# Starting a convolution's later units two loop iterations earlier, six per iteration in place of eight

## The chip, the cores and the metric

The kernel runs on one core of a Trainium2 chip. The metric is device time in microseconds (us) of one execution; three runs were timed, and the median counts. Engines work through instruction queues of their own, each in order, and wait for one another by semaphores: TensorE (PE in the profile, PEld for its weight loads) multiplies matrices, VectorE (DVE), ScalarE (ACT) and GpSimd (POOL) do the element-wise work and reductions, SyncE (SP) issues the transfers.

## The reference

x is 16 batches of 128 x 256, ctx (the context) the same, mask 16 x 1 x 256. Four blocks follow one another, each added to x:

```python
# block 1: a long convolution of an outer product, for each of 16 heads of 8 rows
kv  = einsum('bhil,bhjl->bijhl', k, v)                 # k = v = ctx
y   = irfft(rfft(kv, 512) * rfft(ssm_kernel, 512))[..., :256]
out = einsum('bijhl,bhil->bjhl', y + kv * D, layernorm(x))
x = x + out
# block 2: feed-forward with quantised weights and activations, 256 -> 1024 -> 256
x = x + bit_linear(silu(bit_linear(xn, gate)) * bit_linear(xn, val), out_w)   # xn = layernorm(x)
# block 3: masked attention of 16 heads of 8, queries from layernorm(x), keys and values from ctx
# block 4: logits over 512 genes, the best 32, softmax, two small products, tanh, product with rms-norm(x)
```

## The kernel before, in words

The convolution is done as a product with a Toeplitz matrix, in 64 **units**: unit u is head u % 16 of quarter u // 16, a quarter being four batches. A unit has four steps on three engines. POOL's `products(u)` (L891) forms the outer product kv of one head for four batches, into one of two buffers. TensorE's `convolve(u)` (L275) multiplies it with the head's Toeplitz matrix into one of two PSUM banks. VectorE's `apply_query(u)` (L1369) multiplies the bank by the normalised x into `prod`, and `sum_terms(u)` (L1376) reduces that into yT. By the two buffers `products(u)` waits for the convolution of unit u - 2, and by the two banks `convolve(u)` waits for `apply_query(u - 2)`.

The 16 units of the first quarter are done in a prologue. Then comes a software pipeline over the 16 batches. Each engine has a loop over m, with its steps in an order written out by hand; the argument of a step, such as m - 2, is the batch that it works on, and a step outside 0 to 15 does nothing. The 48 later units are placed among these steps by

```python
def later_convolve(m, j):
    u = H + PER * m + j
    if m >= 0 and u < UNITS:
        convolve(u)
```

and its likes `later_products`, `later_query` and `later_sum`. With PER = 8 and the argument m - 2, iterations 2 to 7 of TensorE's loop hold eight units each, and iterations 0 and 1 none. VectorE holds units 0 to 2 of an iteration in its own iteration of that number and the others at the start of the next.

The steps around them: `transpose_y(m)` (L369) brings the convolution's result of batch m into batch layout and waits until the units of its quarter are summed. `first_sum` (L1431) adds x, `gather_x1` and `moments_x1` (L1417, L1421) take its mean and variance, POOL's `normalise_x1` (L915 to L920) normalises it, at the end of POOL's iteration. `largest_x`, `quantum_x` and `scale_x` (L1451, L1458, L1464) find the quantisation scale, POOL's `scale_parts` (L952 to L960) and `quantise_x` (L942) use it, and `transpose_xq` (L379, L380) transposes the result. The feed-forward of batch b is `gate` and `value` in two halves each (L384, L385; `gate(b, 0)` starts iteration b + 2, after `maxima`), ScalarE's `tanh_gate` (L1177) and `copy_value` (L1185), VectorE's `open_gate` (L1472), POOL's `gate_times_value` (L968), VectorE's `largest_hidden` (L1481) to `scale_hidden` (L1500), ScalarE's `quantise_hidden` (L1193), `transpose_hidden` (L411, at the end of the iteration), ScalarE's copies (L1201) and `ffn_product` (L423) in the next iteration; `second_sum` (L1510) adds it, and `normalise_x2` closes POOL's iteration. One PSUM bank, X5, passes through gate, hidden and product, so that `gate` of the next batch waits for the copy at L1201.

Attention joins later: `project_qk` (L434, L435) from iteration 5, POOL's three-way split of q and k into bf16 parts (`split_qk`, L39 to L45) from its iteration 5, `maxima` (L463 and VectorE's L1543) from iteration 7, `scores` (L479) with ScalarE's exponentials (L1228) and `values` (L492) from iteration 8; the fourth block's steps from iteration 10 on. The banks that `scores` uses are those of the convolution, so the first scores wait until all 64 units have been read. Transposed weights are made at the prologue's end and in iterations 1 and 2 (`weights_T`, L294; `projection_weights`, L307 and L310, which waits for ScalarE's copies at L1130; `choice_weights`, L319).

Of the kernel before, what the change touches and what calls it, by code (L numbers as in the profile page):

```python
# [29 lines left out]
NEG = 1000000.0  # L30
GONE = -1.0e30
TOPK = 32
PER = 8
GAMMA_AT = 7


# [11 lines left out]
def build(nc, a, out):  # L48
# [27 lines left out]
    with ExitStack() as ctx:  # L76
# [169 lines left out]
        def _(pe):  # L246
# [300 lines left out]
            for m in range(B + 11):  # L547
                maxima(m - 7, 0)
                transpose_maxima(m - 8)
                gate(m - 2, 0)  # L550
                logits_product(m - 10)
                maxima(m - 7, 1)
                value(m - 2, 0)
                later_convolve(m - 2, 0)
                transpose_y(m)
                later_convolve(m - 2, 1)
                gate(m - 2, 1)
                scores(m - 8, 0)
                later_convolve(m - 2, 2)
                out_weights(m - 1)  # L560
                value(m - 2, 1)
                maxima(m - 7, 2)
                transpose_weights(m - 11)
                scores(m - 8, 1)
                later_convolve(m - 2, 3)
                project_qk(m - 5)
                projection_weights(m - 1)
                maxima(m - 7, 3)
                scores(m - 8, 2)
                transpose_xq(m - 1)  # L570
                later_convolve(m - 2, 4)
                values(m - 8, 0)
                scores(m - 8, 3)
                maxima(m - 7, 4)
                expressed(m - 11)
                scores(m - 8, 4)
                values(m - 8, 1)
                later_convolve(m - 2, 5)
                maxima(m - 7, 5)
                scores(m - 8, 5)  # L580
                down_up(m - 11)
                ffn_product(m - 3)
                scores(m - 8, 6)
                maxima(m - 7, 6)
                choice_weights(m - 2)
                later_convolve(m - 2, 6)
                values(m - 8, 2)
                scores(m - 8, 7)
                maxima(m - 7, 7)
                later_convolve(m - 2, 7)  # L590
# [222 lines left out]
        def _(pool):  # L813
# [235 lines left out]

            for m in range(B + 12):  # L1050
                final_sum(m - 12)
                later_products(m - 2, 0)
                add_output_bias(m - 2)
                later_products(m - 2, 1)
                scale_parts(m - 1)
                later_products(m - 2, 2)
                chosen_weights(m - 11)
                later_products(m - 2, 3)
                output_scale(m - 3)
                quantise_x(m - 1)  # L1060
                later_products(m - 2, 4)
                gate_times_value(m - 2, 0)
                later_products(m - 2, 5)
                gate_times_value(m - 2, 1)
                later_products(m - 2, 6)
                later_products(m - 2, 7)
                split_qk(m - 5)
                mask_context(m - 4)
                add_attention(m - 9)
                normalise_x1(m)  # L1070
# [255 lines left out]
        def _(dve):  # L1326
# [52 lines left out]
            def later_query(m, j):  # L1379
                u = H + PER * m + j  # L1380
                if m >= 0 and u < UNITS:
                    apply_query(u)

            def later_sum(m, j):
                u = H + PER * m + j
                if m >= 0 and u < UNITS:
                    sum_terms(u)
# [229 lines left out]
                    s("x7_free"), 1)  # L1617

            for m in range(B + 12):
                later_sum(m - 3, 2)  # L1620
                later_query(m - 3, 3)
                bias_and_mask_qk(m - 6)
                later_sum(m - 3, 3)
                maxima(m - 8, 3)
                later_query(m - 3, 4)
                top_next(m - 11, 1)
                inverse_weight_sum(m - 12)
                maxima(m - 8, 4)
                later_sum(m - 3, 4)
                top_strike(m - 11, 1)  # L1630
                largest_hidden(m - 3)
                later_query(m - 3, 5)
# [6 lines left out]
                later_sum(m - 3, 5)  # L1639
                maxima(m - 8, 6)  # L1640
                moments_x3(m - 10)
                second_sum(m - 4)
                later_query(m - 3, 6)
                top_bias(m - 11)
                down_times_up(m - 12)
                gather_x2(m - 4)
                maxima(m - 8, 7)
                moments_x2(m - 4)
                later_sum(m - 3, 6)
                top_strike(m - 11, 2)  # L1650
                later_query(m - 3, 7)
                largest_x(m - 1)
                top_next(m - 11, 3)
                quantum_x(m - 1)
                maxima(m - 7, 0)
                scale_x(m - 1)
                later_sum(m - 3, 7)
                top_strike(m - 11, 3)
                open_gate(m - 2, 0)
                later_query(m - 2, 0)  # L1660
                maxima(m - 7, 1)
                top_first(m - 10)
                later_sum(m - 2, 0)
                first_sum(m)
                later_query(m - 2, 1)
                top_strike(m - 10, 0)
                gather_x1(m)
                later_sum(m - 2, 1)
# [5 lines left out]
                later_query(m - 2, 2)  # L1674

# [27 lines left out]
```

## Time and profile before

| what | value |
|---|---|
| median of 3 runs | 609.87 us |
| lowest, highest | 608.46, 612.29 us |
| profiled execution: time | 611.78 us |
| profiled execution: span | 609.8 us |
| busy in the span: PE, DVE, ACT, POOL | 487.1, 453.0, 344.7, 399.9 us |
| mean granted TensorE clock | 0.911 |

The span is the time from the first to the last instruction of the profiled execution; its time has a little more around it. Busy time is the sum of instructions' durations; register, semaphore and DMA-issuing instructions are not in it. The granted clock is the share of full speed that TensorE was given; its two levels are 1.2 and 2.4 GHz. A row of busy times holds a stretch of the span, its length, the busy us (and instructions) of PE, PEld, DVE, ACT and POOL, the granted clock, the busy share of the DMA engines and their GB/s. In timelines "[1.09 <-POOL kv L891]" behind an instruction says that its engine was idle for 1.09 us before it, and that POOL's line 891, which writes kv, ended that wait. Tile names are those of the memory first allotted, so one name can stand for several things: ctx_all and w_raw hold x1 and the hidden values, w_int the q and k parts and the maxima.

### The profile page before, as it was taken

To read this page: it belongs to the slowest core of one execution; us is meant where nothing else is said; L and a number is where in the kernel's file an instruction comes from. 1 tells how busy PE (TensorE), PEld (TensorE's weight loads), DVE (VectorE), ACT (ScalarE), POOL (GpSimd) and SP (SyncE) were. 2 spreads that over 40 slices of the span, in tenths; PEclk is the share of its full clock that TensorE was granted. 3 is DMA by queue.
4 is the path that set the end of the run, shared out by engine and by line. 5 is a ranking of instruction groups with operands and counts; after the bars stand their busy time and mean duration, and the time that the engine had idled before them with its cause. 6 is when DMAs were issued, how large, how long until landed. Compare 5 with 4: busy or idle time off the path is not lost.

```text
span 609.8 us, 11293 instructions
## 1 busy us (share of the span) xinstructions
PE 487.1 (80%) x3617; PEld 285.3 (47%) x3633; DVE 453.0 (74%) x885; ACT 344.7 (57%) x578; POOL 399.9 (66%) x711
## 2 busy tenths in 40 slices
PE   1576779988878877989889889889788788787463
PEld 1465657766655543444454444444444343333121
DVE  4564659987669977789889899898787777864341
ACT  1246724323121576778877888888665676667221
POOL 6688479999887867667788878867554551342221
PEclk9878879999789998989999999999889997978855
DMA  6950120001542257366465554563573555210100
GB/s 210 371 113 6 29 53 27 14 14 34 103 101 36 71 79 140 92 105 135 96 101 129 115 105 117 103 117 96 85 156 100 100 106 135 44 22 29 46 9 17
DMA packets 92175, 54.29 MB, mean 89 GB/s; under 512 B 14851, under 2 KB 91844, under 8 KB 92118
## 3 DMA queue, kind: packets, MB, share of 16 engines
q1 hardware_dynamic: 92118, 53.58, 40.1%
q8 instruction: 29, 0.48, 0.4%
q14 instruction: 28, 0.23, 0.1%
HBM read 35.64 MB, written 17.42 MB: 87 GB/s over the span
## 4 chain that ended last, share of the span: by engine, by line
PE 25%; issue 24%; POOL 23%; POOLq 14%; DVE 7%; ACT 5%; SPq 1%; DMA 0%; DVEq 0%; ACTq 0%
PE pair L275 6%; POOL kv L891 4%; PE bank L492 4%; POOLq L919 3%; DVE w_int L1543 3%; POOL w_raw L968 3%; POOLq L917 3%; POOLq L42 3%; POOL yT L848 2%; ACT cT L1228 2%; POOL w_int L45 2%; PE pair L463 2%; PE bank L384 2%; POOL toep L1032 2%; POOLq L40 2%
## 5 line engine op out<-in xcount | busy, mean ns | idle before, releaser
L1543 DVE TENSOR_REDUCE w_int<-pair 128x4 f32<-128x1024 f32 x128 | 155.2, 1213 | 44.1 <-PE pair L463 43.7
L1228 ACT ACTIVATE cT<-pair 128x1024 f32<-128x1024 f32 x128 | 130.9, 1023 | 35.0 <-PE pair L479 32.5
L275 PE MATMUL pair<-kv,toep 128*128 128x256 f32 x384 | 106.8, 425 | 20.7 <-POOL kv L891 13.8
L275 PEld LDWEIGHTS pair<-kv,toep 128*128 128x128 f32 x384 | 78.5, 214 | 38.5 <-POOL kv L891 14.8
L891 POOL TENSOR_TENSOR kv<-cT 128x512 f32<-128x512 f32 x64 | 66.0, 1038 | 19.5 <-PE pair L275 13.2
L492 PE MATMUL bank<-cT,v_aug 128*32 128x256 f32 x1024 | 74.1, 410 | 0.0
L479 PE MATMUL pair<-w_raw,KS 57*128 57x256 bf16 x512 | 51.4, 280 | 27.9 <-ACT cT L1228 18.7
L1369 DVE TENSOR_TENSOR prod<-pair,qT 128x512 f32<-128x512 f32 x64 | 43.8, 684 | 33.3 <-PE pair L275 32.9
L463 PE MATMUL pair<-KS,w_raw 54*128 54x256 bf16 x512 | 51.2, 279 | 11.2 <-DVE w_int L1543 10.7
L479 PEld LDWEIGHTS pair<-w_raw,KS 57*128 57x128 bf16 x512 | 16.8, 96 | 64.8 <-ACT cT L1228 43.3
L1177 ACT ACTIVATE w_raw<-bank,st 128x512 f32<-128x512 f32 x32 | 22.0, 687 | 40.3 <-PE bank L385 40.2
L968 POOL TENSOR_TENSOR w_raw<-w_raw 128x512 f32<-128x512 f32 x32 | 40.6, 1271 | 6.3 <-ACT w_raw L1185 5.2
L1376 DVE TENSOR_REDUCE yT<-prod 128x64 f32<-128x512 f32 x64 | 43.4, 678 | 1.2
L1193 ACT ACTIVATE w_raw<-w_raw,st 128x512 f32<-128x512 f32 x32 | 21.3, 714 | 40.3 <-DVE st L1500 40.3
L1595 DVE MATCH_REPLACE8 toep<-best,toep 128x512 f32<-128x512 f32 x64 | 43.2, 675 | 0.0
L492 PEld LDWEIGHTS bank<-cT,v_aug 128*32 128x32 f32 x1024 | 28.1, 114 | 26.2 <-issue 15.4
L1032 POOL TENSOR_TENSOR toep<-toep 128x512 f32<-128x512 f32 x16 | 20.3, 1268 | 29.9 <-ACT best_e L1265 29.9
L384 PE MATMUL bank<-wgvT,ctx_all 128*128 128x512 bf16 x112 | 36.0, 392 | 4.8 <-ACT ctx_all L1201 1.9
L463 PEld LDWEIGHTS pair<-KS,w_raw 54*128 54x128 bf16 x512 | 17.5, 95 | 47.5 <-DVE w_int L1543 25.8
L521 PE MATMUL bank<-wcT,qT 128*128 128x512 f32 x64 | 34.9, 672 | 0.5 <-ACT qT L1242 0.5
L1602 DVE MAX8 best<-toep 128x8 f32<-128x512 f32 x48 | 32.8, 684 | 0.5
L918 POOL TENSOR_TENSOR st<-st,half_neg 128x1 f32<-128x1 f32 x48 | 26.6, 554 | 7.9 <-issue 1.3
(168 smaller groups left out, 987.9 us busy)
## 6 DMA issues: line engine op xcount, KB each, us to landing
w_raw<-scr_q SPq DMA_DIRECT2D x32, 192.0 KB
KS<-scr_k SPq DMA_DIRECT2D x32, 192.0 KB
scr_q<-w_int SPq DMA_DIRECT2D x16, 192.0 KB, 2.4
scr_k<-w_int SPq DMA_DIRECT2D x16, 192.0 KB, 2.6
scr_o<-qT SPq DMA_DIRECT2D x64, 36.0 KB
yT<-in_x SPq DMA_DIRECT2D x4, 512.0 KB, 7.3
ctx_all<-in_ctx SPq DMA_DIRECT2D x4, 512.0 KB, 7.7
x_b<-in_x SPq DMA_DIRECT2D x16, 128.0 KB, 5.4
```

The costliest lines, as they stand in the source:

```text
L275: mm = pe.matmul(bank[:, lh * n:(lh + 1) * n], toep[:, h, (lh - sh) * P:(lh - sh + 1) * P], rhs[:, sh, :], start=(sh == 0), stop=(sh == lh))
L384: pe.matmul(bank[:], xqT[:, k, :], wgvT[:, k, at:at + 512], start=(k == 0), stop=False)
L463: mm = pe.matmul(M[:, at:at + L], QS[b % 3][rows, g, th * P:(th + 1) * P], KS[b % 3][rows, g, :], start=True, stop=True)
L479: mm = pe.matmul(SC[:, at:at + L], KS[b % 3][rows, g, sh * P:(sh + 1) * P], QS[b % 3][rows, g, :], start=True, stop=True)
L492: mm = pe.matmul(O[32 * jj:32 * jj + 32, 0:L], v_aug[b % 2][:, sh, 4 * q + jj, :], probs[(2 * q + jj // 2) % 4][:, jj % 2, sh * L:(sh + 1) ...
L891: pool.tensor_tensor(kv[u % 2][:], ch.unsqueeze(3).broadcast_to(shape), ch.unsqueeze(2).broadcast_to(shape), ALU.mult).then_inc(s("kv_read ...
L968: pool.tensor_tensor(h, h, val[half], ALU.mult).then_inc(s("hid_ready"), 1)
L1228: act.activation(probs[g % 4].rearrange("p j l -> p (j l)"), SC[:], ACT.Exp).then_inc(s("scores_free"), 1)
L1369: dve.tensor_tensor(prod[u % 2][:], banks[2 + u % 2][:].rearrange("p (r j i) -> p r j i", j=HD, i=HD), qh.unsqueeze(2).broadcast_to([P, KL ...
L1376: dve.tensor_reduce(yT[:, q].rearrange("p s b c -> p (s b) c")[:, :, heads], prod[u % 2][:], AX.X, ALU.add).then_inc(s("terms_summed"), 1)
L1543: dve.tensor_reduce(neg_max[:, :, 2 * g:2 * g + 2].rearrange("p t j -> p j t"), M[:].rearrange("p (j t s) -> p j t s", t=KL, s=L), AX.X, A ...
L1595: dve.match_replace(left, best[:, 8 * r:8 * r + 8], logits[b % 2] if r == 0 else left, GONE).then_inc(s("best_struck"), 1)
```

## The change

PER goes from 8 to 6, and the later units' steps are called with m in place of m - 2 (on VectorE, m - 1 in place of m - 3). So iterations 0 to 7 hold six units each. The calls for the sixth and seventh of eight go away; the others keep their places among the other steps. What a unit does, its buffers and its waits stay the same.

```diff
-PER = 8
+PER = 6
...
# TensorE's loop
-                later_convolve(m - 2, 0)
+                later_convolve(m, 0)
                 transpose_y(m)
-                later_convolve(m - 2, 1)
+                later_convolve(m, 1)
                 gate(m - 2, 1)
...
                 choice_weights(m - 2)
-                later_convolve(m - 2, 6)
                 values(m - 8, 2)
                 scores(m - 8, 7)
                 maxima(m - 7, 7)
-                later_convolve(m - 2, 7)
                 transpose_hidden(m - 2)
...
# POOL's loop
-                later_products(m - 2, 4)
+                later_products(m, 4)
                 gate_times_value(m - 2, 0)
-                later_products(m - 2, 5)
+                later_products(m, 5)
                 gate_times_value(m - 2, 1)
-                later_products(m - 2, 6)
-                later_products(m - 2, 7)
                 split_qk(m - 5)
...
# VectorE's loop
-                later_sum(m - 3, 2)
-                later_query(m - 3, 3)
+                later_sum(m - 1, 2)
+                later_query(m - 1, 3)
                 bias_and_mask_qk(m - 6)
...
                 second_sum(m - 4)
-                later_query(m - 3, 6)
                 top_bias(m - 11)
...
                 moments_x2(m - 4)
-                later_sum(m - 3, 6)
                 top_strike(m - 11, 2)
-                later_query(m - 3, 7)
                 largest_x(m - 1)
...
                 scale_x(m - 1)
-                later_sum(m - 3, 7)
                 top_strike(m - 11, 3)
                 open_gate(m - 2, 0)
-                later_query(m - 2, 0)
+                later_query(m, 0)
...
-                later_sum(m - 2, 0)
+                later_sum(m, 0)
                 first_sum(m)
...
```

## Rows read from the trace of the kernel before

**Rows 1.** Busy time (PE, PEld, DVE, ACT, POOL, clock), iterations 0-1, then 2 to 7.

```profile
72.50:81.10 8.60, 3.45 (x34) 2.53 (x32) 2.72 (x9) 3.95 (x7) 4.74 (x16) 0.82 0.32 77
81.10:98.80 17.70, 17.26 (x80) 13.28 (x81) 14.05 (x28) 6.21 (x13) 15.75 (x25) 0.89 0.08 23
98.80:114.70 15.90, 15.44 (x80) 12.11 (x81) 14.61 (x30) 6.54 (x13) 14.71 (x24) 1.00 0.08 27
114.70:130.60 15.90, 15.44 (x80) 12.11 (x81) 15.21 (x32) 5.49 (x11) 14.38 (x25) 1.00 0.14 26
130.60:149.70 19.10, 17.03 (x85) 12.77 (x86) 16.16 (x34) 5.56 (x11) 17.78 (x26) 1.00 0.00 0
149.70:174.30 24.60, 20.04 (x96) 15.49 (x97) 16.94 (x35) 6.07 (x12) 21.10 (x34) 0.86 0.43 85
174.30:205.10 30.80, 24.11 (x127) 16.22 (x128) 25.22 (x44) 6.07 (x12) 23.03 (x42) 0.89 0.36 68
```

**Rows 2.** Timeline, iterations 0 to 2: TensorE, VectorE, POOL (start, us).

```profile
73.75 1.06 PE L294 MATMUL pair<-ident,w_int 128*128 128x128 bf16 x16
...
76.48 0.52 PE L307 MATMUL pair<-ident,small_raw 128*128 128x128 f32 x3 [1.67 <-ACT woT L1130]
...
79.20 0.69 PE L379 MATMUL bank<-ident,ctx_all 128*128 128x128 f32 x2 [1.76 <-POOL ctx_all L942]
...
83.24 2.28 PE L275 MATMUL pair<-kv,toep 128*128 128x256 f32 x6
...
76.08 0.42 DVE L1451 TENSOR_REDUCE st<-ctx_all 128x1 f32<-128x256 f32 x1 [2.04 <-POOL ctx_all L920]
...
74.14 0.19 POOL L915 TENSOR_SCALAR st<-st 128x1 f32<-128x1 f32 x1 [6.59 <-DVE st L1421]
...
78.66 0.48 POOL L942 TENSOR_SCALAR ctx_all<-ctx_all,st 128x256 f32<-128x256 f32 x1
```

**Rows 3.** Chain of waits, iteration 3 (start, us, what).

```profile
107.02 2.75 PE pair L275 x12
```

**Rows 4.** Timeline of iteration 3: TensorE, POOL, VectorE, ScalarE.

```profile
98.81 0.38 PE L384 MATMUL bank<-wgvT,ctx_all 128*128 128x512 bf16 x1 [0.45 <-ACT ctx_all L1201]
...
113.15 1.09 PE L411 MATMUL bank<-ident,w_raw 128*128 128x128 f32 x8
...
114.72 0.38 PE L384 MATMUL bank<-wgvT,ctx_all 128*128 128x512 bf16 x1 [0.48 <-ACT ctx_all L1201]
...
108.12 1.27 POOL L968 TENSOR_TENSOR w_raw<-w_raw 128x512 f32<-128x512 f32 x1
...
109.74 1.21 DVE L1481 TENSOR_REDUCE st<-w_raw 128x1 f32<-128x1024 f32 x1
...
112.15 1.33 ACT L1193 ACTIVATE w_raw<-w_raw,st 128x512 f32<-128x512 f32 x2 [4.46 <-DVE st L1500]
```

**Rows 5.** Timeline, end of iteration 4 to 6: POOL, then TensorE.

```profile
131.88 1.04 POOL L891 TENSOR_TENSOR kv<-cT 128x512 f32<-128x512 f32 x1
...
143.42 1.04 POOL L891 TENSOR_TENSOR kv<-cT 128x512 f32<-128x512 f32 x1
...
144.70 1.04 POOL L891 TENSOR_TENSOR kv<-cT 128x512 f32<-128x512 f32 x1 [0.24 <-PE pair L275]
...
154.23 1.04 POOL L891 TENSOR_TENSOR kv<-cT 128x512 f32<-128x512 f32 x1
...
132.97 1.56 PE L275 MATMUL pair<-kv,toep 128*128 128x256 f32 x6 [1.09 <-POOL kv L891]
...
155.32 2.93 PE L275 MATMUL pair<-kv,toep 128*128 128x256 f32 x6 [4.40 <-POOL kv L891]
```

**Rows 6.** Timeline of iteration 7: TensorE, then VectorE.

```profile
177.86 0.61 PE L463 MATMUL pair<-KS,w_raw 54*128 54x256 bf16 x4 [2.97 <-DVE w_int L1543]
...
182.46 0.69 DVE L1369 TENSOR_TENSOR prod<-pair,qT 128x512 f32<-128x512 f32 x1 [3.41 <-PE pair L275]
...
200.97 0.68 DVE L1369 TENSOR_TENSOR prod<-pair,qT 128x512 f32<-128x512 f32 x1
```

More of the change, by code:

```diff
@@ L553, in _ @@
                 value(m - 2, 0)
-                later_convolve(m - 2, 0)
+                later_convolve(m, 0)
                 transpose_y(m)
-                later_convolve(m - 2, 1)
+                later_convolve(m, 1)
                 gate(m - 2, 1)
                 scores(m - 8, 0)
-                later_convolve(m - 2, 2)
+                later_convolve(m, 2)
                 out_weights(m - 1)
@@ L564, in _ @@
                 scores(m - 8, 1)
-                later_convolve(m - 2, 3)
+                later_convolve(m, 3)
                 project_qk(m - 5)
@@ L570, in _ @@
                 transpose_xq(m - 1)
-                later_convolve(m - 2, 4)
+                later_convolve(m, 4)
                 values(m - 8, 0)
@@ L577, in _ @@
                 values(m - 8, 1)
-                later_convolve(m - 2, 5)
+                later_convolve(m, 5)
                 maxima(m - 7, 5)
@@ L1051, in _ @@
                 final_sum(m - 12)
-                later_products(m - 2, 0)
+                later_products(m, 0)
                 add_output_bias(m - 2)
-                later_products(m - 2, 1)
+                later_products(m, 1)
                 scale_parts(m - 1)
-                later_products(m - 2, 2)
+                later_products(m, 2)
                 chosen_weights(m - 11)
-                later_products(m - 2, 3)
+                later_products(m, 3)
                 output_scale(m - 3)
                 quantise_x(m - 1)
-                later_products(m - 2, 4)
+                later_products(m, 4)
                 gate_times_value(m - 2, 0)
-                later_products(m - 2, 5)
+                later_products(m, 5)
                 gate_times_value(m - 2, 1)
-                later_products(m - 2, 6)
-                later_products(m - 2, 7)
                 split_qk(m - 5)
@@ L1619, in _ @@
             for m in range(B + 12):
-                later_sum(m - 3, 2)
-                later_query(m - 3, 3)
+                later_sum(m - 1, 2)
+                later_query(m - 1, 3)
                 bias_and_mask_qk(m - 6)
-                later_sum(m - 3, 3)
+                later_sum(m - 1, 3)
                 maxima(m - 8, 3)
-                later_query(m - 3, 4)
+                later_query(m - 1, 4)
                 top_next(m - 11, 1)
@@ L1628, in _ @@
                 maxima(m - 8, 4)
-                later_sum(m - 3, 4)
+                later_sum(m - 1, 4)
                 top_strike(m - 11, 1)
                 largest_hidden(m - 3)
-                later_query(m - 3, 5)
+                later_query(m - 1, 5)
                 quantum_hidden(m - 3)
@@ L1638, in _ @@
                 gather_x3(m - 10)
-                later_sum(m - 3, 5)
+                later_sum(m - 1, 5)
                 maxima(m - 8, 6)
@@ L1656, in _ @@
                 scale_x(m - 1)
-                later_sum(m - 3, 7)
                 top_strike(m - 11, 3)
                 open_gate(m - 2, 0)
-                later_query(m - 2, 0)
+                later_query(m, 0)
                 maxima(m - 7, 1)
                 top_first(m - 10)
-                later_sum(m - 2, 0)
+                later_sum(m, 0)
                 first_sum(m)
-                later_query(m - 2, 1)
+                later_query(m, 1)
                 top_strike(m - 10, 0)
                 gather_x1(m)
-                later_sum(m - 2, 1)
+                later_sum(m, 1)
                 open_gate(m - 2, 1)
@@ L1673, in _ @@
                 mask_denominators(m - 9)
-                later_query(m - 2, 2)
+                later_query(m, 2)
 _IN = dict(x="x", ctx_2048="ctx", mask_Bx1x2048_fk1="mask", L0_xattn_ssm_kernel="ssm", L0_xattn_D="d",
```

## The prediction

> **What bounds the kernel now.** I read the busy time of the engines in windows cut at the start of each batch's gate product, because that product is where the feed-forward chain of one batch hands over to the next [rows 1]. The reader is to see two kinds of stretch. The 8.6 us from 72.5 to 81.1 (the loop's iterations 0 and 1) are nearly empty: TensorE is busy 3.45 us, VectorE 2.72, GpSimd 4.74. In the stretches of iterations 2 to 4 (17.7, 15.9, 15.9 us) TensorE, VectorE and GpSimd are all above 79%, and TensorE is at 97%. So the change takes work from where everything is full to where everything is idle, and by busy time it looks like a plain gain. What decides is which chain runs through each stretch, so next I read the timeline of the first two iterations [rows 2], the chain of waits in iteration 3 [rows 3] and the four engines' timelines there [rows 4], then POOL and TensorE in iterations 4 to 6 [rows 5], and VectorE in iteration 7 [rows 6].
>
> **Price of a unit.** One unit is six fp32 matmul instructions, 2.75/2 = 1.37 us of TensorE [rows 3], one product of 1.04 us on POOL [rows 5] and a multiply of 0.69 us [rows 6] with a reduction of about the same size on VectorE. The same 48 units run before and after; no DMA and no wait is new. Only their place in three in-order queues differs.
>
> **Iterations 0 and 1: a loss of 12.4 us.** Here the first batch walks alone through a chain: y transposed, x1 normalised on POOL (74.14 to 76.0), reduced on VectorE at 76.08, scaled and quantised on POOL to 78.66 + 0.48 = 79.14, transposed at 79.20, first gate product at 81.1 [rows 1, 2]. The idle time is this chain's latency, and the new units stand in front of its steps in the same queues. I replay it:
> - TensorE starts six units at 72.5: with some 0.3 for the y transposes (the two of x1 at 79.20 took 0.69, at the lower clock) they end at 72.5 + 0.3 + 6 x 1.37 = 81.0.
> - POOL has the six products in front of the normalisation. The operand has two buffers, so the sixth product waits for the fourth unit: 72.5 + 0.3 + 4 x 1.37 = 78.3, plus 1.04 is 79.3. The normalisation takes 1.9 as now and ends at 81.2 (76.0 now).
> - VectorE must sum the sixth unit before it reduces x1: about 82.3. From there to the quantised x1 took 79.14 - 76.08 = 3.06, and two more products now lie in between: 82.3 + 3.06 + 2.08 = 87.4. The last two products end at 89.5.
> - TensorE meanwhile does four units of iteration 1, the output weights' transposes (1.06) and, after a wait of 1.67 for ScalarE, the small ones (0.52 and as much again) [rows 2]. The transposes of x1 come at about 90.8, two units follow, and the gate product starts at 93.5, that is 12.4 late.
>
> Ends: if TensorE never waited, twelve units (16.4) and 2.8 us of transposes end at 91.7, a loss of 10.6. The loss at the other end is the second rival below.
>
> **Iteration 2: a gain of 1.8.** It takes 17.7 us against 15.9 for the next [rows 1]. Its first unit took 2.28 us [rows 2], against 1.37 for a unit at full rate, and the granted clock is 0.82 before and 0.89 in it: TensorE had idled, and this is 1.2 GHz in place of 2.4. With the units in front of it TensorE no longer idles, so it should run as iteration 3, 15.9. The 0.35 of the next part is not booked here: the second batch's scale now comes after the last unit of iteration 1 on VectorE, and POOL's third product waits for it.
>
> **Iterations 3 and 4: a gain of 0.35 each, not 2.7.** This is the main choice. TensorE is the chain of waits from gate to gate [rows 3], and two units less are 2.75 us. But the units removed are the last two of eight, just ahead of the hidden transposes. Behind them the feed-forward chain arrives almost at the same time: the gate product starts at 98.81; the second half of gate times value runs on POOL from 108.12 to 109.39; VectorE's maximum starts at 109.74; ScalarE quantises from 112.15, the first half to 112.82; and TensorE comes to the hidden transposes at 113.15 [rows 4]. Without the two units TensorE waits for ScalarE until 112.82, so the next gate moves from 114.72 by 0.33. What stands earlier in that chain (three units ahead of POOL's fifth product, which stands ahead of gate times value) is not touched. VectorE and POOL get about 2 us of slack that nobody uses.
>
> **Iterations 5 and 6: a gain of 2.25 each.** From iteration 4's end POOL is late: TensorE waits 1.09 us for a product at 132.97 and 4.40 at 155.32 [rows 5]. The new work there is the three-way split of q and k, which sits behind the eighth product. POOL runs from the product at 131.88 to the one at 154.23 with almost no gap, so what is taken out of it comes off: the seventh at 143.42 and the eighth, up to 144.70 + 1.04, are 2.3 us less a few hundredths. I take 2.25 for both iterations. What is next behind POOL is the gate chain: 15.55, and at most the 1.6 us by which TensorE's work grows there (17.03 against 15.44 [rows 1]), is 17.2, against a POOL period of 22.35 - 2.25 = 20.1; so the gain holds.
>
> **Iteration 7: a gain of 1.8.** Its first unit is slow too (VectorE waits 3.41 for it at 182.46, TensorE had waited 2.97 at 177.86 [rows 6]). With POOL less late the gate product arrives about when the first maxima do, TensorE's gap shrinks to under 1.1, and 1.09 left the clock at 2.4 (1.56 for the unit at 132.97 [rows 5]); I book 1.2. In iteration 6 the gap shrinks only from 4.40 to about 2.2. That lies between 1.09 (full rate after it) and 2.97 (half rate), nearer to the second, so I book nothing; at full rate it would give 1.1 more. From there VectorE is busy without a gap, and four instructions of two units leave it. Only one of them, at 200.97, stands ahead of the last maximum of batch 0, from which the split, the maximum rows and the first scores follow. So 0.6 is passed on; 2.4 if all four count.
>
> The Trainium skill (TensorE: Matmul & The Clock Gate, section Why this matters for your kernels) asks for no long idle gaps between bursts of matmuls, since the clock falls to half after them. The rows agree (2.93 us for a unit after 4.40 of idle, 1.56 after 1.09); applied to both gaps it would take the sum 1.1 lower.
>
> **The sum.** 12.4 - 1.8 - 0.35 - 0.35 - 2.25 - 2.25 - 1.8 = +3.6 us. After iteration 8 the program is the same, and its chain (exponentials, value products, maxima) starts that much later and ends that much later. The profiled execution has a span of 609.8 and a time of 611.78, 1.98 around it; it would be 615.4. The median of three is 609.87, 1.9 below the profiled one, and the measurement is a median, so I forecast 609.87 + 3.6 = 613.5. A measurement of this kernel tells about 1% (6 us) from no change: the forecast is "no change", on its slow side.
>
> **Rivals.**
> 1. The middle iterations give back all that TensorE loses. For it: 97% busy in 98.8 to 130.6, and a chain that names only TensorE [rows 1, 3]. Against it: the 0.33 us between ScalarE's end and the transposes [rows 4]. Iterations 2 to 4 would gain 2.75 each more or less in full, 7.2 us more than I book: 606.3, and 604.5 with the least loss in front. It decides if the hidden transposes follow the sixth unit without a wait. The Trainium skill (Perfetto Trace Analysis, section Optimization Strategy) says that regimes in which different engines are the contended one may gain by being interleaved; by that rule this rival is the expected case, and no row here yet bears it out.
> 2. Slower: TensorE runs the first twelve units at 1.2 GHz. For it: the stretch's granted clock of 0.82 and the 2.28 us unit that follows [rows 1, 2]. Each unit then costs 0.9 more, 10.9, less some 2.5 of waiting that it hides: 613.5 + 8.4 = 621.9. It is over +1% from about five slow units on. Against it: the clock fell behind idle time, which now is filled.
> 3. The units do not really start early, because some wait holds them (the transposed quarters, the weights' copies): then all is as before, 609.9. The quarters are copied well before 72.5, so this is unlikely.
>
> **How the numbers follow.** Forecast 0.68, first rival 0.13, second 0.14, third 0.05. The low end takes the least front loss (-1.8), the 1.8 more that VectorE may pass on and the 1.1 of clock: 608.8, less 1.4 for the scatter of the runs (608.46 to 612.29) 607.4; I put it at 606, so that the first rival's 606.3 is in. The high end has no clock gained in iterations 2 and 7 (+2.7) and 2 of scatter: 618.5. Faster by over 1% (under 603.8) needs the first rival, the least loss and a fast draw: 0.08. Slower by over 1% is the second rival and the forecast's upper tail: 0.20. The rest, 0.72, is within 1%.
>
> **What would show it.** The first gate product near 93.5; gate-to-gate distances of 15.5 to 15.9 in iterations 2 to 4, with TensorE idle ahead of the hidden transposes and ScalarE's quantisation named; TensorE's wait for a product in iteration 6 down to about 2; the first scores product 2 to 5 us later than now. It is wrong if the gate comes before 91 or after 96, or if gate-to-gate in iterations 3 and 4 falls below 15.

## The result and the profile after

The changed kernel takes 617.63 us, the median of 4 runs (612.29 to 618.33), against 609.34 for 4 runs of the kernel before (608.46 to 612.29). The ratio is 1.0108, 95% interval 1.0061 to 1.0154: about 1% slower, at the edge of what a measurement of this kernel tells from no change, and inside the forecast's range, some 3 to 4 us above the forecast itself. (Here and below a time is the median of all runs, while a ratio leaves out runs counted as slow, those more than 1.5% above the quickest of the same kernel.) The profiled execution took 617.44 us with a span of 615.3, against 611.78 and 609.8.

The busy time of the changed kernel in windows cut at the same instruction as in [rows 1], the first gate product of each batch; the columns are those of [rows 1].

```profile
73.75:95.31 21.56, 19.11 (x106) 15.34 (x103) 16.20 (x31) 3.94 (x7) 15.92 (x26) 1.00 0.12 31
95.31:112.06 16.75, 14.10 (x71) 10.71 (x69) 14.24 (x30) 5.90 (x12) 14.79 (x27) 0.94 0.10 25
112.06:129.18 17.12, 14.61 (x71) 10.81 (x70) 13.10 (x27) 6.69 (x12) 12.14 (x19) 0.90 0.10 23
129.18:146.26 17.08, 14.57 (x70) 10.80 (x69) 13.09 (x27) 5.65 (x10) 13.13 (x25) 0.90 0.13 24
146.26:163.75 17.49, 14.62 (x74) 10.94 (x74) 13.21 (x26) 5.71 (x11) 15.35 (x25) 0.96 0.07 19
163.75:185.50 21.75, 17.02 (x86) 12.93 (x86) 14.33 (x30) 6.16 (x12) 19.02 (x32) 0.92 0.52 107
185.50:212.51 27.01, 20.76 (x117) 13.29 (x115) 22.68 (x40) 6.19 (x12) 19.78 (x36) 0.94 0.33 56
```

Stretch by stretch against [rows 1]: the front takes 21.56 in place of 8.2 (+13.4), iteration 2 takes 16.75 in place of 17.9 (-1.1), iterations 3 and 4 take 17.12 and 17.08 in place of 15.9 (**+1.2 each**), iterations 5 to 7 take 17.49, 21.75 and 27.01 in place of 19.1, 24.6 and 30.8 (-1.6, -2.9, -3.8). The sum is +6.4. (The loop also started 1.25 us later in this execution, in code that the change doesn't touch; in the profiled executions of the kernels below it lies between 72.5 and 74.8.)

The 8.2 and 17.9 are not the 8.60 and 17.7 of [rows 1]. A half of a gate is two products at L384 and one at L385 behind them, but in the trace of the kernel before the first product of every batch's gate is not recorded, so that [rows 1] is cut at the second one. The first batch's gate there, and in e6 below, a kernel that like it has no unit in front (its lines from there on are one further down):

```profile
81.10 0.63 PE L384 MATMUL bank<-wgvT,ctx_all 128*128 128x512 bf16 x1 [1.11 <-ACT ctx_all L1171]
...
80.75 1.01 PE L385 MATMUL bank<-wgvT,ctx_all 128*128 128x512 bf16 x2 [0.73 <-ACT ctx_all L1171]
```

The first of the two starts 0.38 ahead of the second in e6 (and 0.22 to 0.24 ahead in later batches, at the full rate). By an estimate from these distances the front of the kernel before took 8.2 us, as in e6 (8.22) and e2 (8.21), and its iteration 2 took 17.9.

The odd rows are the third and the fourth. TensorE, VectorE and POOL all work less there than in iterations 3 and 4 before (14.6 us of TensorE against 15.44), and the stretch got longer; and the granted clock is 0.90 where it was 1.00. The timeline of TensorE in the changed kernel shows the place, at the end of iterations 3 to 5:

```profile
123.83 1.04 PE L423 MATMUL bank<-woT,ctx_all 128*128 128x256 bf16 x8
127.37 1.97 PE L411 MATMUL bank<-ident,w_raw 128*128 128x128 f32 x8 [2.51 <-DVE ctx_all L1506]
129.18 1.04 PE L384 MATMUL bank<-wgvT,ctx_all 128*128 128x512 bf16 x2
...
144.46 1.97 PE L411 MATMUL bank<-ident,w_raw 128*128 128x128 f32 x8 [2.51 <-DVE ctx_all L1506]
...
162.41 1.09 PE L411 MATMUL bank<-ident,w_raw 128*128 128x128 f32 x8 [2.62 <-DVE ctx_all L1506]
```

Two things are to be seen. Where the two units stood, TensorE is idle for 2.5 us, and then the hidden transposes take 1.97 in place of 1.09 [rows 4] and a pair of gate products 1.04 in place of about 0.6: TensorE is at 1.2 GHz for some microseconds, on the feed-forward chain itself. And what ends the idle time is not ScalarE, as the forecast had it, but VectorE's line 1506, the second sum, which reads the bank that the transposes are to write. (The third idle time, 2.62 us long, left the clock at the full rate; so it doesn't fall every time.)

The Trainium skill (Perfetto Trace Analysis, section Optimization Strategy) reads a gap that repeats on the engine that should be full as a possible sign of too little room for the next tile, PSUM included. The trace agrees: 2.5 to 2.6 us at the end of each of the iterations 3 to 6, ended by the instruction that empties a bank. The last experiment shows how little that room is worth here.

### The profile page after: what moved, and what is told of

The parts are those of the page before. It is cut to its first block, busy times and chain, and to the rows that moved or that the text cites. A ratio compares the mean times of both kernels' runs of the same rounds, so it can differ in the third digit from the quotient of the medians.

```text
span 615.3 us, 11309 instructions
## 1 busy us (share of the span) xinstructions
PE 487.9 (79%) x3633; PEld 283.5 (46%) x3633; DVE 454.4 (74%) x885; ACT 345.2 (56%) x578; POOL 400.0 (65%) x711
## 4 chain that ended last, share of the span: by engine, by line
PE 23%; issue 23%; POOL 23%; POOLq 16%; DVE 8%; ACT 5%; DMA 1%; SPq 1%; DVEq 0%; ACTq 0%
PE pair L275 6%; POOL kv L889 4%; PE bank L492 4%; POOLq L917 3%; POOLq L42 3%; POOLq L915 3%; POOL w_raw L966 3%; POOL yT L846 2%; POOL w_int L45 2%; DVE w_int L1539 2%; PE bank L384 2%; POOL toep L1030 2%; POOLq L44 2%; POOLq L40 2%; PE pair L463 2%
## 5 line engine op out<-in xcount | busy, mean ns | idle before, releaser
L275 PE MATMUL pair<-kv,toep 128*128 128x256 f32 x384 | 104.1, 416 | 21.0 <-POOL kv L889 13.5
L275 PEld LDWEIGHTS pair<-kv,toep 128*128 128x128 f32 x384 | 75.8, 207 | 38.6 <-POOL kv L889 16.2
L889 POOL TENSOR_TENSOR kv<-cT 128x512 f32<-128x512 f32 x64 | 66.1, 1038 | 28.1 <-PE pair L275 21.8
L384 PE MATMUL bank<-wgvT,ctx_all 128*128 128x512 bf16 x128 | 40.1, 396 | 0.3 <-ACT ctx_all L1197 0.3
L1038 POOL TENSOR_TENSOR toep<-qT 128x256 f32<-128x256 f32 x16 | 11.6, 726 | 33.5 <-ACT qT L1283 33.2
```

The costliest lines, as they stand in the source:

```text
L275: mm = pe.matmul(bank[:, lh * n:(lh + 1) * n], toep[:, h, (lh - sh) * P:(lh - sh + 1) * P], rhs[:, sh, :], start=(sh == 0), stop=(sh == lh))
L384: pe.matmul(bank[:], xqT[:, k, :], wgvT[:, k, at:at + 512], start=(k == 0), stop=False)
L889: pool.tensor_tensor(kv[u % 2][:], ch.unsqueeze(3).broadcast_to(shape), ch.unsqueeze(2).broadcast_to(shape), ALU.mult).then_inc(s("kv_read ...
```

## The experiments

Two theories. **Clock on the chain**: the middle iterations gave back nothing because they were never TensorE's, and they lost 1.2 us each because the idle time behind the sixth unit lets the clock fall. **Rival, load**: the loss there comes from the moved units themselves (order of the queues, POOL and VectorE arriving later), and the clock is only a sign of it. Then it is asked what each part of the move costs or gives: front, middle, end.

Kernels with another distribution than the two given take the list of the kernel before, with its eight places in an iteration, and a table that says which places of which iteration hold a unit:

```diff
-PER = 8
+SLOTS = (...)
...
+    UNIT_AT = dict(zip(((m, j) for m, js in enumerate(SLOTS) for j in js), range(H, UNITS)))
...
-                u = H + PER * m + j
-                if m >= 0 and u < UNITS:
-                    convolve(u)
+                if (m + 2, j) in UNIT_AT:
+                    convolve(UNIT_AT[m + 2, j])
```

and the same for the product, the query and the sum. In the cuts below `eight` and `six` stand for the lists (0, ..., 7) and (0, ..., 5); the two kernels that leave units out have also a list of the units that are left. The distances between the first gate products, in us, from their starts in the trace of each kernel (the first column from the loop's start, which is the start of the y transposes or, in the changed order, of the unit ahead of them); the last column is the sum against the corrected row of the kernel before:

```
                      units in iterations 0-7   front    2      3      4      5      6      7     sum
before, as recorded   0 0 8 8 8 8 8 8            8.60  17.71  15.91  15.92  19.04  24.62  30.78
before, corrected     0 0 8 8 8 8 8 8            8.2   17.9   15.9   15.9   19.0   24.6   30.8
after                 6 6 6 6 6 6 6 6           21.56  16.75  17.12  17.08  17.49  21.75  27.01  +6.4
after, again (e5)     6 6 6 6 6 6 6 6           21.57  16.29  15.92  17.31  18.52  22.11  26.78  +6.2
e1_filler             6 6 6 6 6 6 6 6           21.57  16.30  15.92  15.92  17.07  21.01  27.17  +2.6
e2_middle (12 out)    0 0 6 6 6 6 6 6            8.21  17.85  17.60  17.38  18.54  22.13  26.77  -3.9
e3_front              6 6 8 8 8 8 4 0           21.57  16.38  15.91  15.92  19.03  23.08  18.89  -1.6
e4_spread             2 2 8 8 8 6 6 8           12.20  15.93  15.91  15.91  19.04  21.75  27.09  -4.5
e6_late (4 out)       0 0 8 8 8 6 6 8            8.22  18.53  15.92  15.92  19.03  21.75  26.82  -6.1
e7_tuned              2 2 8 8 8 6 6 8            9.42  17.79  15.91  15.92  19.03  20.98  27.09  -6.2
e8_eight              2 6 8 8 8 6 6 4           16.12  16.37  15.91  15.92  19.49  22.05  25.81  -0.7
e9_sum_first          6 6 6 6 6 6 6 6           21.55  16.30  15.74  15.75  17.05  21.08  27.25  +2.4
```

**e1_filler: the idle time filled.** The changed kernel, and in iterations 2 to 6 five products on TensorE that nobody reads, where the two units stood.

```diff
                 choice_weights(m - 2)
+                if 2 <= m <= 6:
+                    for n in range(5):
+                        pe.matmul(O[:, 0:L], ident[:], toep[:, n, :], start=True, stop=True)
```

> The changed kernel with five fp32 products of 128 x 256 that nobody reads, on TensorE in iterations 2 to 6, where the seventh and eighth unit stood. Theory (the emptied place lets TensorE idle 2.4 us ahead of the hidden transposes, and the granted clock then falls while it is on the feed-forward chain): the transposes at L411 go from 1.94-1.97 us back to 1.09, gate to gate in iterations 2 to 4 from 16.8-17.1 to 15.6-15.9, and the time falls by 3 to 5 us to about 613. Rival (those iterations grew because the move delayed a step on VectorE, POOL or ScalarE): the fillers change nothing or cost up to 1 us each, 617 to 620.

Measured: 612.64 (12 runs), ratio to before 1.005, interval 1.0018 to 1.0083. TensorE in its trace, end of iteration 4 (line 588 is the filler):

```profile
123.85 2.32 PE L588 MATMUL bank<-toep,ident 128*128 128x256 f32 x10
126.52 1.09 PE L411 MATMUL bank<-ident,w_raw 128*128 128x128 f32 x8 [0.34 <-DVE ctx_all L1509]
127.86 0.39 PE L384 MATMUL bank<-wgvT,ctx_all 128*128 128x512 bf16 x1 [0.25 <-ACT ctx_all L1200]
```

and its windows of iterations 3 and 4:

```profile
111.94:127.86 15.92, 15.32 (x79) 11.75 (x80) 13.09 (x27) 6.61 (x13) 12.05 (x20) 1.00 0.08 26
127.86:143.78 15.92, 15.32 (x80) 11.76 (x80) 13.10 (x28) 5.50 (x11) 13.17 (x25) 1.00 0.13 25
```

More work on TensorE makes the iterations shorter: 15.92 twice, clock 1.00, transposes 1.09. The clock theory is shown, the load theory falls, since POOL's and VectorE's queues are those of the changed kernel. But 15.92 is also exactly the distance with eight units: the chain has its own length. The filler gives TensorE nearly the load of the two units (15.32 us against 15.44), so that this run alone doesn't show that the load is without effect; e5 has the case, an iteration with six units and nothing in their place that took 15.92 as well.

**e5_again: the changed kernel a second time**, with no edit, to see how much of its loss comes back.

> The changed kernel once more, beside the others on the same chip. Theory: 1.006 to 1.015 of the kernel before, and in its trace the emptied places of iterations 2 to 4 show TensorE idle for 2.4 to 2.5 us and the hidden transposes at 1.9 us in some or all of them; runs that are quick are those with a higher mean granted clock. Rival (the first four timings were an unlucky draw): 0.995 to 1.005.

Measured: 617.77 (6 runs, 611.77 to 621.61), ratio 1.0103, interval 1.0045 to 1.0161. TensorE's hidden transposes in this execution:

```profile
110.14 1.18 PE L411 MATMUL bank<-ident,w_raw 128*128 128x128 f32 x8 [2.37 <-ACT w_raw L1189]
126.03 1.25 PE L411 MATMUL bank<-ident,w_raw 128*128 128x128 f32 x8 [2.50 <-DVE ctx_all L1506]
143.35 1.49 PE L411 MATMUL bank<-ident,w_raw 128*128 128x128 f32 x8 [2.51 <-DVE ctx_all L1506]
161.40 1.97 PE L411 MATMUL bank<-ident,w_raw 128*128 128x128 f32 x8 [2.61 <-DVE ctx_all L1506]
```

The window of iteration 3:

```profile
111.46:127.38 15.92, 13.32 (x70) 9.94 (x70) 13.09 (x27) 6.61 (x13) 11.99 (x20) 0.98 0.09 25
```

The same idle times as in the first execution, to 0.02 us, and another outcome: the one at the end of iteration 2 left the clock at the full rate, those of iterations 3 and 4 let it fall only while the transposes ran (1.25 and 1.49 us), so that the loss falls into the next stretch, and that of iteration 5 let it fall at once (1.97, against 1.09 in the first execution). Iteration 3 therefore took 15.92 with 13.32 us of TensorE's work, and iteration 5 18.52 against 17.49. So whether such an idle time costs anything, and which step pays, changes from execution to execution. In the four runs of the first comparison the shortest, 612.29, had a granted clock of 0.931, and the other three, 617.4 to 618.3, had 0.917 to 0.920.

**e2_middle: only the middle's part.** The kernel before with six units in each of iterations 2 to 7 and none in front; the 12 units of the two last places are left out, so that it computes less of the convolution.

```diff
+SLOTS = ((), (), (0, 1, 2, 3, 4, 5), (0, 1, 2, 3, 4, 5), ...)
```

> Left out: twelve of the 48 later units (the seventh and eighth of each iteration 2 to 7); nothing is added to iterations 0 and 1. It is the change's second half alone. Theory (what leaves the middle is worth little, and the loss comes from iterations 0 and 1): gate to gate in iterations 2 to 4 grows by about 1 us each, iterations 5 and 6 shrink by about 4 each, 7 stays, so about 605, and the changed kernel's 617 is 12 to 13 above it. Rival (TensorE bounds the middle and gives back what it loses): 12 x 1.37 = 16 us less, about 593.

Measured: 602.8 (12 runs), ratio 0.9846, interval 0.9806 to 0.9886, 9.4 us less than before. Had each of iterations 2 to 4 given back all of TensorE's 2.75 beside what the later ones give, it would have been 593. Its trace, of a run of 607.5 and so one of its longer ones, has the loss of the middle without a single unit in front: iteration 2 takes 17.85 as before, 3 and 4 take 1.7 and 1.5 more, behind the idle times of the changed kernel:

```profile
117.06 1.13 PE L412 MATMUL bank<-ident,w_raw 128*128 128x128 f32 x8 [2.50 <-DVE ctx_all L1508]
118.41 1.03 PE L385 MATMUL bank<-wgvT,ctx_all 128*128 128x512 bf16 x2 [0.22 <-ACT ctx_all L1201]
```

So the move of units to the front isn't needed for it, the emptied places are enough. What this kernel gives back comes from iterations 5 to 7: 0.5, 2.5 and 4.0. My expectation, about 4 in each of 5 and 6 and nothing in 7, had their sum about right and the places wrong.

**e3_front: the twelve early units, the middle as before.** Eight units stay in each of iterations 2 to 5; four are left for iteration 6, none for 7.

```diff
+SLOTS = ((0, 1, 2, 3, 4, 5), (0, 1, 2, 3, 4, 5), eight, eight, eight, eight, (0, 1, 2, 3), ())
```

> Six units in iterations 0 and 1 as in the change, but eight in iterations 2 to 5, four in iteration 6, none in 7: the first half of the change, with the middle left full. Theory (the first batch's chain waits behind the twelve units, 12 to 13 us; the rest of the early iterations goes as before): first gate at about 95, gate to gate 15.9 in iterations 2 to 4, iteration 6 some 5 us shorter, about 615. Rival (the twelve units cost little in front and the change loses in the emptied middle): about 605.

Measured: 607.43 (6 runs, 599.47 to 616.7), ratio 0.9874, interval 0.9803 to 0.9944. My expectation of 615 missed. The front costs the same 21.57, and iterations 3 and 4 keep their 15.91 and 15.92 with eight units at full rate; that part held. What I had wrong is the end: without units, iteration 7 takes 18.89 in place of 30.78. By the distances the kernel is 1.6 us ahead of the one before at the last gate product; the ratio says 3 to 12 us. But the ratio is that of its three quickest runs alone: all six average 607.8, 2.5 less than the average of the kernel before. What lies behind the last gate product is taken up below.

**e4_spread: units taken only where they are late, put where they fit.** Two in each of iterations 0 and 1, six in 5 and 6, eight elsewhere.

```diff
+SLOTS = ((2, 3), (0, 1), eight, eight, eight, six, six, eight)
```

> Two units in iterations 0 and 1 each, in places behind the y transposes, eight in 2 to 4, six in 5 and 6, eight in 7. Theory (the first two iterations have idle time for about four units and no more, only iterations 5 and 6, where POOL is late, gain from fewer units): the first gate at most 1.5 us late, 15.9 from gate to gate in 2 to 4, 4 us less in each of 5 and 6: about 602. Rival (what POOL gives back in 5 and 6 is lost again to the next bound, VectorE's maxima in 7): 609 to 611.

Measured: 603.65 (12 runs), ratio 0.990, interval 0.9864 to 0.9936: faster than both kernels, by about 1% than the one before. TensorE in its front and in iterations 5 and 6:

```profile
74.23 0.39 PE L369 MATMUL bank<-ident,yT 128*128 128x128 f32 x2
74.46 2.75 PE L276 MATMUL pair<-kv,toep 128*128 128x256 f32 x12
78.82 1.56 PE L276 MATMUL pair<-kv,toep 128*128 128x256 f32 x6 [1.61 <-POOL kv L891]
...
86.43 0.59 PE L384 MATMUL bank<-wgvT,ctx_all 128*128 128x512 bf16 x2 [0.73 <-ACT ctx_all L1170]
...
151.88 1.09 PE L411 MATMUL bank<-ident,w_raw 128*128 128x128 f32 x8 [2.61 <-DVE ctx_all L1507]
...
156.81 2.43 PE L276 MATMUL pair<-kv,toep 128*128 128x256 f32 x6 [2.12 <-POOL kv L891]
```

Four units in front cost 4.0 us, and iteration 2 gives 1.9 of it back, at the full rate from its first instruction (15.93 against 17.9): the forecast's term for iteration 2, here at its full size. The 2.12 of idle ahead of the unit at 156.81 did cost it the clock (2.43 for a unit), as the forecast had chosen for iteration 6.

**e6_late: only the end's part.** The kernel before without the two last units of iterations 5 and 6; these four units are left out.

```diff
+SLOTS = ((), (), eight, eight, eight, six, six, eight)
```

> Left out: four of the 48 later units (the seventh and eighth of iterations 5 and 6); all else as before the change. Theory (only there does POOL hold up the loop): about 2 us per unit, 7 to 8 us less, 602 to 603; the kernel with four units in front, 603.65, then paid 1 to 2 us for them. Rival (the gain in the spread kernel came from the clock and not from POOL): 1.0 us per unit or less, 606 to 610.

Measured: 601.17 (6 runs), ratio 0.9855, interval 0.9806 to 0.9903. Iterations 5, 6 and 7 give 0.0, 2.9 and 4.0 us. Iteration 7 has its eight units still and gives 4.0, so its gain is not that of its own missing units. All of it lies ahead of VectorE's first multiply in the iteration: from the gate product to there it is 4.3 us here and 8.4 before (the multiplies start at 176.20 and, [rows 6], at 182.46), and from there to the next gate product 22.5 and 22.4. In that place TensorE waits 0.70 for the first maxima in place of 2.97, and keeps its clock (1.00 for the iteration, 0.89 before); and since iteration 5 gives nothing here and in e4, where iteration 4 has eight units, the 1.6 of the changed kernel there goes with the two units taken out of iteration 4.

**e7_tuned: the spread of e4 with the four early units placed engine by engine** behind the first batch's steps, and the filler of e1 in iterations 5 and 6 (not in the cut).

```diff
+SLOTS_PE = ((2, 3), (3, 4), eight, eight, eight, six, six, eight)
+SLOTS_POOL = ((2, 3), (0, 1), ...)
+SLOTS_DVE = ((2, 3), (0, 2), ...)
```

> The spread kernel with the two units of iteration 1 placed by engine: on TensorE behind the weights' and x1's transposes, on VectorE the second behind the moments of x1, on POOL as before; and five products of 128 x 256 that nobody reads on TensorE in iterations 5 and 6, in the emptied places. Theory (the weights' transposes waited for a unit whose product was late; the clock fell once in iteration 6): first gate 9.6 us after the loop's start in place of 12.2, iteration 6 at full clock, 600 to 601. Rival (the y transposes and the chain behind them, not the first gate, set what follows): no change, 603 to 604.

Measured: 603.75 (6 runs), ratio 0.9892, interval 0.9839 to 0.9945, not to be told from e4: the 600 to 601 of the theory was missed, the rival's 603 to 604 came out. The first gate product comes 9.42 us after the loop's start (9.6 expected): placed with the chain in mind, four units cost 1.2 us in front, not 4.0. Iteration 2 then takes 17.79 again, so that of the 2.8 us won in front 1.9 are lost behind it. There TensorE is at its full rate, but its first and its third unit wait for POOL's products; in e4 no unit of iteration 2 waits:

```profile
84.66 1.56 PE L281 MATMUL pair<-kv,toep 128*128 128x256 f32 x6 [0.80 <-POOL kv L899]
...
89.03 1.56 PE L281 MATMUL pair<-kv,toep 128*128 128x256 f32 x6 [0.47 <-POOL kv L899]
```

So the earlier gate product came ahead of POOL. The filler did its part: iteration 6 takes 20.98 in place of 21.75.

**e8_eight: eight early units.**

```diff
+SLOTS = ((2, 3), six, eight, eight, eight, six, six, (0, 1, 2, 3))
```

> As the spread kernel, but six units in iteration 1 in place of two, and four in iteration 7 in place of eight. Theory (beyond the first four, a unit in front costs TensorE's full 1.37 us, and one taken from iteration 7 gives back 0.5 to 1.0): 4 x 1.37 - 3 = +2.5 on the spread kernel, about 606. Rival (the front has more idle time than four units' worth): 602 or less.

Measured: 604.09 (12 runs), ratio 0.9942, interval 0.9901 to 0.9983. The front's price is 7.9 us for eight units, between 4.0 for four and 13.4 for twelve: 1.0 to 1.4 us for each. With four units in place of eight iteration 7 is only 1.3 us shorter than in e4.

**e9_sum_first: what ends the idle time.** e1 with the second sum ahead of the sixth unit's sum on VectorE.

```diff
+                second_sum(m - 4)
                 later_sum(m - 1, 5)
                 maxima(m - 8, 6)
                 moments_x3(m - 10)
-                second_sum(m - 4)
```

> The changed kernel with the five unread products on TensorE, and on VectorE the second sum of a batch placed ahead of the sixth unit's sum in place of behind it. Theory: what releases the hidden transposes is VectorE's second sum, which empties the bank that they write, and not ScalarE's quantisation; in the kernel with the filler the sum ran from 125.99 to 126.46, the transposes began at 126.52, and ScalarE's first half was ready at about 126.18. With the sum some 0.6 earlier the transposes should start with ScalarE's first half, 0.28 to 0.34 earlier, and the distance from gate to gate in iterations 3 and 4 fall from 15.92 to about 15.6, the idle time ahead of the transposes then ended by ScalarE. Rival, as forecast: ScalarE is what ends last, and the order on VectorE changes nothing: 15.92 again. In time the theory gives some 1 us less than the filler alone, 611 to 612, too little to be told from no change; the distances decide.

Measured: the hidden transposes of its iteration 4 in the timeline of TensorE:

```profile
122.52 2.32 PE L588 MATMUL bank<-toep,ident 128*128 128x256 f32 x10
125.04 1.18 PE L411 MATMUL bank<-ident,w_raw 128*128 128x128 f32 x8 [0.20 <-ACT w_raw L1192]
126.36 0.60 PE L384 MATMUL bank<-wgvT,ctx_all 128*128 128x512 bf16 x2
```

The releaser is ScalarE now, and gate to gate is 15.74 and 15.75 in iterations 3 and 4 (first gate products at 110.62, 126.36 and 142.11). So VectorE's second sum was what came last; but the gain is 0.17, about half of what I expected, since the transposes begin 0.86 after ScalarE's start (124.18), where I had counted 0.67. The time, 617.39 (4 runs, 610.33 to 620.28; ratio 1.0123, interval 1.0042 to 1.0204), was expected at 611 to 612; its interval overlaps that of e1, and 0.17 us in an iteration is far below what either can tell.

## Why the prediction came out as it did

**Front, +12.4: right, by its own steps.** From the loop's start, forecast and measured: the first six units end at 8.5 and 8.5 (75.33 + 6.93 - 73.75); POOL's sixth product ends at 6.8 and 6.9 (79.61 + 1.04 - 73.75); VectorE reduces x1 at 9.8 and 10.1; POOL has quantised x1 at 14.9 and 15.1 (88.39 + 0.48 - 73.75); the gate product starts at 21.0 and 21.56. The other 0.4 of the 13.4 is the gate product of before, 0.4 earlier than it was read. These are the rows of its timeline, TensorE's, POOL's and VectorE's; [rows 2] has the same steps of before.

```profile
73.75 1.51 PE L275 MATMUL pair<-kv,toep 128*128 128x256 f32 x6
...
75.33 6.93 PE L275 MATMUL pair<-kv,toep 128*128 128x256 f32 x30
...
92.39 0.38 PE L379 MATMUL bank<-ident,ctx_all 128*128 128x128 f32 x2
...
95.31 0.59 PE L384 MATMUL bank<-wgvT,ctx_all 128*128 128x512 bf16 x2
...
79.61 1.04 POOL L889 TENSOR_TENSOR kv<-cT 128x512 f32<-128x512 f32 x1 [0.41 <-PE pair L275]
...
88.39 0.48 POOL L940 TENSOR_SCALAR ctx_all<-ctx_all,st 128x256 f32<-128x256 f32 x1
...
83.82 0.41 DVE L1447 TENSOR_REDUCE st<-ctx_all 128x1 f32<-128x256 f32 x1
```

**Iteration 2, -1.8: right in kind, low in size.** It measured -1.1, and -1.6 in the second execution and in e1. The start at full rate is there. The end of the stretch has the first of the idle times (2.36 us, transposes at 1.94), which the forecast didn't see: 0.45, by e1. The 0.4 that e1's 16.30 still has over e4's 15.93 fits the wait that the forecast named and gave no price, that of POOL's third product for the second batch's scale; TensorE's third unit waits for that product in the changed kernel ("[0.29 <-POOL kv L889]" at 100.51).

**Iterations 3 and 4, -0.35 each: the step that failed.** It read "Without the two units TensorE waits for ScalarE until 112.82, so the next gate moves from 114.72 by 0.33". Two errors. First, the last arrival was neither TensorE nor ScalarE. VectorE in the kernel before:

```profile
112.62 0.47 DVE L1510 SCALAR_TENSOR_TENSOR ctx_all<-bank,st,ctx_all 128x256 f32<-128x256 f32 x1
```

It ends at 113.09, and the transposes start at 113.15 [rows 4]; the units happened to end at the same time and hid it. In e1 it is 126.46 and 126.52, the same 0.06. So there was next to nothing to gain, and e9 shows what the next one behind it is worth: 0.17. Second, and worth more, I booked the idle time as free slack. I had the rule at hand and used it for the long gaps of iterations 6 and 7 alone, not for the gap that the change itself makes. The Trainium skill (TensorE: Matmul & The Clock Gate, section Why this matters for your kernels) asks to avoid long idle gaps between bursts of matmuls; the trace agrees for gaps of 2.4 to 2.5 us (1.94 to 1.97 for the transposes), though not each time (1.09 after 2.62). Forecast -0.7 for both, measured +2.4. This error of 3.1 is the largest of those that make up the 2.8 by which the sum came out higher (+6.4 for +3.6): +1.0 in front, +0.7 in iteration 2, +3.1 here, -1.9 behind. That the time stayed within the range is in part luck, then: the end gave back some of what the middle lost unforeseen.

**Iterations 5 to 7, -6.3: right, low by 1.9.** They gave 8.2: 1.6, 2.9 and 3.8. The cause forecast, POOL's chain of products, holds (e6: 6.8 from four units alone, and 21.75 for iteration 6 in after, e4 and e6 alike). TensorE's wait for a product in iteration 6 came down to 2.12 (at 167.34), as forecast, and the unit behind it stayed slow. Iteration 7 was read wrongly in size. Of its 1.8, the clock was right: TensorE's gap went from 2.97 to 0.69, and its first unit behind it took 1.56 (at 188.19).

```profile
187.00 0.39 PE L463 MATMUL pair<-KS,w_raw 54*128 54x256 bf16 x4 [0.69 <-DVE w_int L1539]
```

But the shorter gap itself, 2.3 us, was not booked, and the 0.6 for VectorE's missing instructions isn't to be seen: e6, with all eight units in that iteration, gains as much, and from VectorE's first multiply to the next gate product it is 22.4 us before, 22.5 in e6 and 22.7 in the changed kernel.

**The rivals.** The first, that the middle gives back all TensorE loses, had its own test ("if the hidden transposes follow the sixth unit without a wait"): they waited 2.4 to 2.6, and an iteration takes 15.92 with eight units (e3), with six and the filler (e1) and once with six alone at the full rate (e5). The second, units at 1.2 GHz in front, is refuted by the front's clock of 1.00 and five units in 6.93 us, 1.39 each. The third, that the units don't start early, by the first unit at 73.75.

**Other signs and figures.** The first product of the scores comes 6.5 us later, counted from the loop's start (208.39 before, 216.12 after, the loop 1.2 later), not 2 to 5: it goes by the sum. The ratio of 1.0108 is just over the 1% to which the forecast gave 0.20. In the high end of the range the clock not gained in iterations 2 and 7 is 1.8 + 1.2 = 3.0 by the forecast's own terms, not 2.7; its 618.5 goes with 3.0.

**What stays open.** At the last gate product the kernels stand at +6.4, +6.2 and +2.6 (after, twice, and e1) and at -4.5, -6.1, -6.2 and -0.7 (e4, e6, e7, e8); the ratios give, on 610, +6.6, +6.3, +3.1, -6.1, -8.8, -6.6 and -3.5, with intervals of 2 to 4 us to either side. All but e8, which lies 0.3 outside, are within them. e2 (-3.9, against -9.4 with 2.4), e3 (-1.6, against -7.7 with 4.3) and e9 (+2.4, against +7.5 with 4.9) are not. For e3 and e9 it depends on which of a few runs are averaged: all six of e3 give -2.5 and not -7.7, and e9's four +6.1, the two quickest of them (610.33 and 614.6) +2.3. The trace of e2 is of one of its longer runs and has the clock's loss in iterations 3 and 4; without that loss, 3.2 us, it would by an estimate stand near -7. What lies behind runs the same instructions in all kernels. From the last gate product of the table to that of the last batch e3 and e7 took 204.69 and 205.49 us, so that the later iterations show no effect of e3's order (e9 took 208.67, for a reason not looked into); from there to the end:

```profile
407.94:597.30 189.36, 138.78 (x1158) 65.99 (x1156) 126.47 (x239) 112.93 (x190) 80.89 (x140) 0.88 0.36 76
404.62:604.96 200.34, 148.97 (x1158) 71.24 (x1156) 126.20 (x239) 113.11 (x190) 80.81 (x140) 0.82 0.34 72
```

The first is e3, the second e7: the same instructions, a granted clock of 0.88 and 0.82, and 11 us between them, more than any sum in the table. No unit is left there that a change could have moved. That is also how far the runs of one kernel lie apart: the kernel before took 604.42 at a clock of 0.921 and 614.72 at 0.908. What decides the clock in that stretch wasn't settled.

## What to carry to other kernels

An engine that is busy for 97% of a stretch need not bound it: look at all that its next instruction waits for, the bank it writes included, since an arrival hidden by 0.06 us takes over as soon as the work is gone. Work taken out of TensorE just ahead of a step on the chain can slow that step, because the idle time may cost the clock; take it from where something is late, not evenly. And idle engines in a start-up phase are not free room: in in-order queues twelve units cost 13.4 us there, four cost 4.0, and the same four placed engine by engine behind the chain's steps 1.2, with 1.9 more lost to waits behind it.

## What was not expected of the hardware

An idle time of 2.1 to 2.6 us on TensorE was followed by the full rate, by half of it or by a fall under way, in the same place of the same kernel, from execution to execution: the transposes behind 2.50 to 2.51 us took 1.97 in one and 1.25 and 1.49 in the other, behind 2.61 to 2.62 us 1.09 and 1.97. After 1.09 us, and after the 0.34 that the filler left, they and the units ran at the full rate. Adding 2.32 us of work that nobody reads to each of five iterations made the kernel faster in every stretch from iteration 2 to 6, by 0.45, 1.2, 1.16, 0.4 and 0.7 us against the first execution of the changed kernel.
